# Softmax sums of a cross attention spread over their heads' rows through memory instead of by a matmul

## The diff under test

The spreading matmul is made only for the last sequence. For the others ScalarE stores the four rows of sums to memory in slot 1 and in slot 4 loads them spread over 128 rows, both on its own queue. As either side of a head pair has the sum beside it in the other half of the columns, 112 columns now hold what 224 held. VectorE inverts them once, and multiplies, in slot 6. Weighing waits for the copy of the sums alone.

```diff
-            SUMS_SLOT, DEN_SLOT, INVERT_SLOTS, SCALE_SLOT, OUT_SLOT = 1, 2, [3, 4], 4, 8
+            SUMS_SLOT, SPREAD_SLOT, INVERT_SLOT, SCALE_SLOT, OUT_SLOT = 1, 4, 6, 6, 8
...
-                        nc.scalar.copy(heads_sum[:, :], OSUM).then_inc(o_copied, 1)
+                        by_side = heads_sum[:, :].rearrange("p (e r n) -> p r e n", r=2, e=2)
+                        nc.scalar.copy(by_side, OSUM.rearrange("p (r e n) -> p r e n", r=2, e=2)).then_inc(o_copied, 1)
+
+                    def store_sums(b):
+                        act.wait_ge(o_copied, b + 1)
+                        nc.scalar.dma_start(sums, heads_sum[16:128:32, :].unsqueeze(1).broadcast_to([4, 2, 4 * N])
+                                            ).then_inc(sums_stored, 16)
+
+                    def spread_sums(b):
+                        act.wait_ge(sums_stored, 16 * (b + 1))
+                        by_side = sums.rearrange("k c (e n) -> (k c e) n", e=2).unsqueeze(1).broadcast_to([16, 8, 2 * N])
+                        nc.scalar.dma_start(sums_spread[:, :], by_side).then_inc(sums_loaded, 16)
...
                                 copy_sums(b - 1)
+                                store_sums(b - 1)
+                            if t == SPREAD_SLOT and later(b, 1):
+                                spread_sums(b - 1)
...
-                    def invert(b, a):
-                        half = slice(2 * N * a, 2 * N * a + 2 * N)
-                        dve.wait_ge(den_done, b + 1)
-                        nc.vector.reciprocal(heads_inverse[:, half], DEN[:, half]).then_inc(den_inverted, 1)
+                    def invert(b):
+                        last = isinstance(b, int) and b == B - 1
+                        dve.wait_ge(*(den_done, 1) if last else (sums_loaded, 16 * (b + 1)))
+                        nc.vector.reciprocal(heads_inverse[:, :], DEN if last else sums_spread[:, :]).then_inc(den_inverted, 1)
...
-                        by_part = [t[:, :].rearrange("p (a n) -> p a n", n=N) for t in (heads_inverse, heads_sum)]
-                        nc.vector.tensor_tensor(heads_out2[:, :, j, 0:N], *by_part, ALU.mult).then_inc(o_scaled, 1)
+                        both_sides = [128, 2, 2, N]
+                        nc.vector.tensor_tensor(heads_out2[:, :, j, 0:N].rearrange("p (r e) n -> p r e n", e=2),
+                                                heads_sum[:, :].rearrange("p (e r n) -> p r e n", r=2, e=2),
+                                                heads_inverse[:, :].rearrange("p (r n) -> p r n", r=2).unsqueeze(2)
+                                                .broadcast_to(both_sides), ALU.mult).then_inc(o_scaled, 1)
...
-                                if t in INVERT_SLOTS:
-                                    invert(b - 1, INVERT_SLOTS.index(t))
+                                if t == INVERT_SLOT:
+                                    invert(b - 1)
...
-                                pe.wait_ge(den_inverted, 2 * b)
+                                pe.wait_ge(o_copied, b)
...
-                                if t == DEN_SLOT:
-                                    denominators(b - 1)
...
-                    denominators(B - 1)
+                    last_denominators()
```

More of the change, by code:

```diff
@@ L77, in shape_constants @@
     head = (row[:, None] // DH == np.arange(H)[None, :]) * 1.0
-    den = (row[:, None] == 32 * (row[None, :] // 32) + 16) * 1.0
+    side = np.where(row[None, :] % 32 < 16, row[None, :] % 32 // 8, row[None, :] % 32 // 24)
+    own_sum = row[:, None] == 32 * (row[None, :] // 32) + 16
+    den = np.concatenate([(own_sum & (side == e)) * 1.0 for e in range(2)], axis=1)
     quarter = (row[:, None] // DH % 4 == np.arange(4)[None, :]) * 1.0
@@ L110, in build @@
         slots = nc.dram_tensor("slots", (SLOTS, WIDTH), F32, kind="Internal").ap()
+        sums = nc.dram_tensor("sums", (4, 2, 4 * N), F32, kind="Internal").ap()
         parts = nc.dram_tensor("parts", (2 * 128 * PAIRS + SLOTS, D), F32, kind="Internal").ap()
@@ L1019, in build @@
             heads_sum = sb2("heads_sum", [128, 4 * N])
-            heads_inverse = sb2("heads_inverse", [128, 4 * N])
+            sums_spread = sb2("sums_spread", [128, 2 * N])
+            heads_inverse = sb2("heads_inverse", [128, 2 * N])
             heads_out2 = sb2("heads_out2", [128, 4, 2, PITCH])
@@ L1137, in build @@
             den_done = sem("den_done")
+            sums_stored = sem("sums_stored")
+            sums_loaded = sem("sums_loaded")
             den_inverted = sem("den_inverted")
@@ L1152, in build @@
             OSUM = PS[:, 6, 0:4 * N]
-            DEN = PS[:, 6, 4 * N:8 * N]
+            DEN = PS[:, 6, 4 * N:6 * N]
             OUT2 = bank("out", 0)[:, 0:D]
@@ L1505, in take_chunks @@
                                     join_max(b, a)
-                    def invert(b, a):
-                        half = slice(2 * N * a, 2 * N * a + 2 * N)
-                        dve.wait_ge(den_done, b + 1)
-                        nc.vector.reciprocal(heads_inverse[:, half], DEN[:, half]).then_inc(den_inverted, 1)
+                    def invert(b):
+                        last = isinstance(b, int) and b == B - 1
+                        dve.wait_ge(*(den_done, 1) if last else (sums_loaded, 16 * (b + 1)))
+                        nc.vector.reciprocal(heads_inverse[:, :], DEN if last else sums_spread[:, :]).then_inc(den_inverted, 1)
                     def scale_heads(b, j, u):
-                        dve.wait_ge(den_inverted, 2 * b + 2)
+                        dve.wait_ge(den_inverted, b + 1)
                         if j == 0 and later(b, 2):
@@ L1657, in last_period @@
                             nc.vector.tensor_copy(slot_rows[:, :, :, D + 1].bitcast(U32), ids)
-                        if t == SCALE_SLOT:
+                        if t == SCALE_SLOT - 2:
                             route(0)
@@ L1694, in _ @@
                     pipelined(dve, period, B)
-                    for a in range(2):
-                        invert(B - 1, a)
+                    invert(B - 1)
                     scale_heads(B - 1, 1, PAIRS - 1)
@@ L1856, in weigh, with last_denominators @@
                         last.then_inc(pv_done, 1)
[L1858 to L1862, removed]
+                    def last_denominators():
+                        pe.wait_ge(o_copied, B)
+                        for e in range(2):
+                            last = nc.tensor.matmul(DEN, C["den"][:, 128 * e:128 * e + 128],
+                                                    heads_sum[:, 2 * N * e:2 * N * e + 2 * N], start=(e == 0), stop=(e == 1))
+                        last.then_inc(den_done, 1)
                     def three_passes(bank_, hi, lo, moving_hi, moving_lo, start=True, stop=True, **more):
```

## The computation

```python
q, k, v = split(query @ wq.T + bq), split(value @ wk.T + bk), split(value @ wv.T + bv)
scores = einsum('bhqd,bhkd->bhqk', q, k) / sqrt(8)
attn = softmax(scores, axis=-1)
ctx = einsum('bhqk,bhkd->bhqd', attn, v)
return merge(ctx) @ wo.T + bo
```

## Baseline

| what | number |
|---|---|
| profiled execution, span | 563.6 us (timed runs 565.48 to 567.53) |
| PE, DVE, ACT, POOL busy, share of the span | 91%, 70%, 57%, 51% |
| one period at 275.80 to 297.40 us: PE, DVE, ACT busy | 21.29, 16.88, 14.11 of 21.60 us |
| granted TensorE clock in the periods | 1.00 |
| reciprocal of 128x112, L1510 | 32 times, 844 ns; the last two together 1.57 us |
| scaling, L1519 | 16 times, 392 ns |
| output projection in slot 8, weights loaded, L1873 | 1.09 us |
| `k_stack<-k_hi`, 187.5 KB; `q_stack<-neg_rows`, 0.5 KB | 4.5 us and 1.7 us to landing |

### Profiler output for the unedited kernel

The page is one execution under the profiler, slowest core; times in us unless marked ns, Lnnn a source line. Parts: engine busy times, 40 slices in busy tenths (PEclk is TensorE's granted clock), DMA queues, the critical chain, the costliest instruction groups (busy, mean ns, idle before and its releaser), DMA issues.

```text
span 563.6 us, 17063 instructions
## 1 busy us (share of the span) xinstructions
PE 510.6 (91%) x6481; PEld 427.9 (76%) x6481; DVE 395.5 (70%) x809; ACT 322.2 (57%) x500; POOL 286.2 (51%) x212
## 2 busy tenths in 40 slices
PE   2699998789999999999999999999999885999991
PEld 1466665367888888888888888888888783899991
DVE  4867578866777877878778788778787783434552
ACT  2466575236667667576576575665766562036760
POOL 4495426564774673664745737637552016523331
PEclk9989999879999999999999999999999997799996
DMA  6009004497755746638547467385374337411103
GB/s 251 1 2 322 27 3 101 80 189 173 166 148 129 164 110 163 144 91 189 119 112 164 128 145 163 86 188 128 91 166 95 73 115 271 163 50 50 48 24 121
DMA packets 30976, 69.77 MB, mean 124 GB/s; under 512 B 15148, under 2 KB 19372, under 8 KB 30852
## 3 DMA queue, kind: packets, MB, share of 16 engines
q1 hardware_dynamic: 29752, 66.77, 47.7%
q0 software_dynamic: 1184, 2.44, 1.2%
HBM read 27.88 MB, written 7.82 MB: 63 GB/s over the span
## 4 chain that ended last, share of the span: by engine, by line
PE 66%; SPq 4%; DVE 4%; DMA 3%; ACT 2%; issue 2%; POOL 2%; ACTq 0%; POOLq 0%
PE PS L1812 14%; PE PS L1836 14%; PE PS L1852 14%; PE PS L1999 7%; PE PS L255 5%; PE PS L2013 3%; PE PS L1865 2%; PE PS L1866 2%; PE PS L1867 2%; ACT k_full L269 2%; SPq L1169 1%; PE PS L1873 1%; SPq L1176 1%; PE PS L1861 1%; DVE chunk_max L1488 1%
## 5 line engine op out<-in xcount | busy, mean ns | idle before, releaser
L1488 DVE TENSOR_REDUCE chunk_max<-PS 128x1 f32<-128x500 f32 x336 | 212.4, 672 | 56.4 <-PE PS L1812 56.3
L1376 ACT ACTIVATE P<-PS 125x896 f32<-125x896 f32 x192 | 171.3, 914 | 127.0 <-PE PS L1836 124.8
L1812 PE MATMUL PS<-k_hi,q_block_hi 128*128 128x500 f32 x336 | 131.0, 439 | 4.7 <-DVE chunk_max L1488 2.6
L278 POOL TENSOR_TENSOR k_lo<-k_full,k_hi 128x500 fp32r<-128x500 f32 x48 | 60.5, 1263 | 132.2 <-ACT k_full L269 129.3
L1836 PE MATMUL PS<-q_stack,k_stack 97*125 97x224 f32 x768 | 121.4, 282 | 1.4 <-ACT P L1376 1.2
L1836 PEld LDWEIGHTS PS<-q_stack,k_stack 97*125 97x125 f32 x768 | 109.5, 191 | 15.2 <-ACT P L1376 5.4
L1852 PE MATMUL PS<-P,values 125*32 125x112 f32 x3072 | 83.8, 261 | 0.8 <-issue 0.7
L1852 PEld LDWEIGHTS PS<-P,values 125*32 125x32 f32 x3072 | 72.0, 110 | 15.4 <-issue 9.9
L1812 PEld LDWEIGHTS PS<-k_hi,q_block_hi 128*128 128x128 f32 x336 | 61.8, 194 | 24.4 <-DVE chunk_max L1488 12.3
L255 PE MATMUL PS<-mats,ctxT 128*125 128x128 f32 x384 | 50.9, 277 | 0.0
L255 PEld LDWEIGHTS PS<-mats,ctxT 128*125 128x125 f32 x384 | 48.0, 192 | 1.3 <-issue 0.7
(11 more groups left out here) (205 smaller groups left out, 705.0 us busy)
## 6 DMA issues: line engine op xcount, KB each, us to landing
k_stack<-k_hi SPq DMA_DIRECT2D x128, 187.5 KB, 4.5
ctxT<-ctx_in SPq DMA_DIRECT2D x16, 750.0 KB, 4.3
k_stack<-k_lo SPq DMA_DIRECT2D x64, 187.5 KB, 4.5
slots<-slots_in SPq DMA_DIRECT2D x1, 4615.0 KB
experts<-wgu_in SPq DMA_DIRECT2D x8, 512.0 KB, 6.1
experts<-wd_in SPq DMA_DIRECT2D x8, 256.0 KB, 6.9
q_stack<-neg_rows SPq DMA_DIRECT2D x112, 0.5 KB, 1.7
tokens<-slots SPq DMA_DIRECT2D x21, 65.0 KB, 1.9
```

What stands on the lines that cost most here:

```text
L278: nc.gpsimd.tensor_tensor(k_lo[:, j, k], k_full[:, k], k_hi[:, j, k].bitcast(F32), ALU.subtract).then_inc(k_lo_ready, 1)
L1376: nc.scalar.activation(P[:, t % RING, :].rearrange("p (a n) -> p a n", a=2), PS[0:KR, 2 * (t % 2):2 * (t % 2) + 2, 0:HALF], ACT.Exp).then_ ...
L1488: nc.vector.tensor_reduce(out=chunk_max[:, n // KC, n % KC:n % KC + 1], in_=PS[:, max_bank(b, n), 0:KW], axis=AX.X, op=ALU.max).then_inc(m ...
L1812: nc.tensor.matmul(PS[:, max_bank(b, n), 0:KW], q_block_hi[:, j, 128 * t:128 * t + 128], k_hi[:, j, KW * c:KW * c + KW], start=True, stop= ...
```

## Measured

The edit cost 1.6% of the run time.

The changed kernel takes 576.98 us (575.65 to 577.95, four runs) against 566.6 us for the kernel before in the same comparison: a ratio of 1.0158, 95% interval 1.012 to 1.0196. It is slower by 10.4 us.

What follows compares the result with a forecast made beforehand. The prediction took TensorE as the bound, busy about 21.5 of 21.6 us per period. About +4.5 us in 15 periods, -0.8 us in the tail and +0.5 us for late transfers led to 571 us, range 563 to 578.

Steps and rivals of the forecast that it cites:

- In even periods the output projection hides most.: Slot 8, even periods: the projection ahead of the turn hides most of the delay, leaving 0.4 us there, +0.1 us net.
- Odd periods: +0.5 us forecast: Odd periods: the turn comes about 1.1 us later, some 0.35 us returns at the next maximum; net +0.8 - 0.3 = +0.5 us.
- the 0.3 us set against it: Odd periods: the gain subtracted from the +0.8 us, from TensorE's removed wait for the reciprocal ahead of the weighing.
- The wait for the reciprocal ahead of the weighing, 0.35 us, comes back.: Ahead of the weighing: TensorE no longer waits for the reciprocal and regains 0.35 us or a little less.
- The matmul's 0.30 us will hardly come back.: First key pass after the removed denominators matmul: TensorE arrives earlier but waits for VectorE 0.48 instead of 0.18 us.
- Late transfers, +0.5 us: Spread sums must land about 3.5 us after slot 4's exponential; late ones cost tenths per period, 0.5 us in all.
- the tail, -0.8 us: The tail, behind the 15 periods: one reciprocal less on its chain saves 0.8 us.
- +4.5 us for 15 periods: The 15 changed periods together: +0.5 us in odd and +0.1 us in even ones, about +4.5 us.

## Afterwards

### Why the prediction had the side right and the size wrong

The forecast was 571 us, 4.1 us above the kernel before. Measured were 576.98 us, 10.4 us above it.

**The main cause.** In a period VectorE takes three row maxima one after the other and joins them, and in slot 8 TensorE transposes the result (the turn); in even periods the output projection stands in slot 8 too, ahead of the turn. The change is slower because it puts a reciprocal and a scaling on VectorE between the second and third of these maxima. They take 1.18 us there, and in slot 8 TensorE waits for the third maximum, 1.11 us in odd periods and 0.85 us in even ones. With the reciprocal one slot earlier and the scaling alone left there, both transfers kept, the kernel took 568.29 us, a ratio of 0.9998 to the kernel before (0.9976 to 1.0021). With matmul and reciprocals as before, no transfer, and two pieces of unused work in that place, it took 575.84 us against 568.48. So work in that place alone makes most of the loss, and taking the reciprocal out of it takes the loss away; with the scaling there the transfers cost nothing that ten runs show.

**How the loss grows.** The time that stood between the two maxima, from the first piece's start to the third maximum's, and what a period lost against the kernel before:

| kernel | between the maxima | odd period | even period |
|---|---|---|---|
| scaling alone in slot 6 | 0.30 us | -0.01 | +0.01 |
| before, plus unused work | 1.01 us | +0.39 | +0.60 |
| the change | 1.18 us | +0.58 | +0.79 |

By these three kernels, about 0.6 us are free in odd periods and 0.4 us in even ones (1.18 - 0.58 and 1.18 - 0.79; 1.01 - 0.39 and 1.01 - 0.60 give the same), and what lies beyond is paid in full. The 13 middle periods made 9.3 us of the 12.3 us between the spans of the profiled pair.

**"In even periods the output projection hides most."** This step failed, and it is most of the miss. The prediction put 0.4 us on the turn there and +0.1 us net on the period; the even period lost 0.79 us. The projection cannot hide the late maximum because it waits for it itself: it writes the PSUM bank whose last reader, three pieces back in the order of the banks, is that third maximum. Before the change the maximum ended at 312.45 us and the projection began at 312.70 without a wait. After it the maximum ended at 321.18 us and the projection began at 321.24, after TensorE had stood for 0.85 us, put down to the maximum; the scaled heads that it reads were done at 320.59. That the projection stands ahead of the turn was read from the timeline; what it waits for had to be read from the order of the banks.

**Odd periods: +0.5 us forecast, +0.58 measured**, but from two misses that nearly cancel. The turn came 1.09 us later, as forecast (1.1), and 0.52 us of that had returned by the weighing of slot 9, not 0.35. Of the 0.3 us set against it 0.04 were there. That the odd period comes out so near is luck.

**"The wait for the reciprocal ahead of the weighing, 0.35 us, comes back."** Wrong. With the wait for the inverses gone, TensorE's weight load still idled 0.36 us there, now with no releaser shown, and the weighing (the matmuls of the exponentials with the values) stood 7.07 us after the copy of the sums instead of 7.11. Such idle time lies ahead of all three weighing groups of a period (0.23 to 0.36 us), also ahead of those that wait for no reciprocal. The kernel before shows it too: in the even period at 308.24 us the same weight load idled 0.36 us with no releaser named, as the second reciprocal had ended by 307.89. So the reciprocal merely ended last, in odd periods, of what the profile could name. The weighing's weights have 32 columns, where the matmul ahead of it has 128. The Trainium skill, TensorEngine Tiling (Array Packing), section "Key Properties", says that a change of tiling mode drains TensorE; by that rule the idle time would belong to the switch. The 0.36 us without a releaser agrees; no run here changes the columns alone, so this cause isn't shown.

**"The matmul's 0.30 us will hardly come back."** Right: after its removal TensorE's next key pass waited 0.40 us for VectorE, 0.18 before, and stood at 2.86 us after the copy of the sums instead of 2.88.

**Late transfers, +0.5 us; the tail, -0.8 us.** The spread sums landed 2.5 to 4.1 us after the issue, and the reciprocal began 5.3 us after it, so the first term was zero. The tail's step held: from the start of the last copy of the sums to the start of the last scaling it took 2.02 us instead of 2.69, in the changed kernel and in the timed one without the loss. That is 0.67 us, too little to show in the times: this timed kernel equals the kernel before within 0.24%.

**The sum.** The forecast had +4.5 us for 15 periods. By its own terms the 13 middle ones, seven odd and six even, would lose 4.1 us; they lost 9.3, and the even ones, 0.7 us each above the forecast, make about 4 of the 5.2 us between. The period of "about 21.6 us" in the forecast is the length of the window that was read; from copy to copy it was 22.06 and 22.57 us. The sum doesn't use it.

**Why over half of the loss stayed in slot 5.** With both pieces moved to slot 5, where VectorE idled 2.10 us, the kernel still took 574.27 us against 568.48. The scaling ran into a subtraction of GpSimd and took 1.09 us in the median instead of 0.39, which pushed the next maxima. All 13 scalings that began within such a subtraction ended 0.24 to 0.25 us behind its end. The Trainium skill, SBUF — State Buffer, section "🔬 SBUF: two separate sides", says that VectorE with two inputs in SBUF and a GpSimd instruction that reads SBUF contend for one pair of ports, and that the first to start holds it for its whole instruction. The trace agrees: the scaling began at 292.97 us, inside GpSimd's subtraction of 292.72 to 293.97, and ended 0.25 us after it (294.22). The transfer had a part in this: the reciprocal ahead of the scaling had waited 0.69 us for the spread sums, and without that wait the scaling would have begun at about 292.3 us, ahead of the subtraction (an estimate from these rows; no run tests it).

**Left open.** All four profiles of kernels with the change show the first sums at 147.4 to 148.0 us, the three without it at 145.2 to 145.4, also the one that is as fast as the kernel before in ten runs; the wider constants don't make it (145.32 us with them). The late ones had a lower granted TensorE clock from 20 to 40 us (0.77 to 0.80, the others 0.91 to 1.00) and in the whole execution (0.954 to 0.958 against 0.965 to 0.966). The kernel before itself spreads in this way: of 19 executions those at 0.957 to 0.959 took 568.4 to 570.8 us and those at 0.963 to 0.969 took 565.4 to 566.7, but no profile of it is of an execution below 0.965. So it stays open whether the change makes the late start or the execution does. As much as 2.7 us of the profiled pair's 12.3 us, and a part of the 10.4 us, may be this spread and not the place in slot 6.

### What to carry to other kernels

Work moved off the busiest engine can cost more than it frees: ask which chain the new place lies in and how much slack that chain has, for each kind of period, and count among the waiters everything that takes a buffer which the delayed piece must free. A wait counts as a gain only if nothing else holds the engine for the same time; look whether the same idle time stands at places that lack the named releaser. And an idle stretch of one engine isn't free if another engine with which it shares a port works in it.

### What the runs showed of the hardware

- A product on VectorE of 128x224 from two tiles in SBUF took 0.39 us alone and up to 1.25 us beside a subtraction of GpSimd; the reciprocal of one tile ahead of it kept its 0.85 us beside the same subtraction's start (292.08 to 292.93 us, the subtraction from 292.72).
- The issue of a transfer on ScalarE's queue shows 0.54 us, and the exponential behind the spread's issue started with no idle time ahead of it; behind the store of 7 KB issued in slot 1 the next exponential started after 0.76 us of idle time (0.16 before). With the scaling alone in slot 6 the same 0.76 us stood there, and the periods were as short as before.
- Runs of one kernel on one chip spread with the granted TensorE clock: the kernel before took 565.36 us at a mean clock of 0.969 and 570.79 at 0.958. In the profiled pair TensorE had nothing to do in the first 9.9 and 10.2 us and then worked 8.1 and 7.7 of the ten microseconds to 20; from 20 to 40 us the clock was 0.91 before and 0.77 after, means over stretches at 2.4 and at 1.2 GHz. Sixteen matmuls of the first self attention took 1.95 us before, from 18.54 us, and 3.59 us after, from 18.80 us.
